# Moments taken two chunks ahead in a first layer and a Haar layer, with set-up placed behind the first moments

**Trace summary.** The page is one execution under the profiler, slowest core; times in us unless marked ns, Lnnn a source line. Parts: engine busy times, 40 slices in busy tenths (PEclk is TensorE's granted clock), DMA queues, the critical chain, the costliest instruction groups (busy, mean ns, idle before and its releaser), DMA issues. The chain is left out here.

```text
span 1306.6 us, 16809 instructions
## 1 busy us (share of the span) xinstructions
PE 1019.2 (78%) x4346; PEld 588.4 (45%) x4346; DVE 1010.9 (77%) x2454; ACT 626.0 (48%) x991; POOL 520.5 (40%) x433
## 2 busy tenths in 40 slices
PE   5599877887787888878786473536967869999996
PEld 4355533443443443434442211114855536666665
DVE  5543589989989889998988977864567779788863
ACT  0034657555555555565575464322414325555553
POOL 1101265655645545655656656541141022222200
PEclk9789988888889787887989675656956969999998
DMA  5000587986977786977879779952000000000000
GB/s 191 4 2 1 132 208 174 210 196 166 212 184 177 176 195 167 214 179 194 206 173 228 197 181 240 240 131 89 0 1 0 1 1 1 9 9 8 16 9 17
DMA packets 50759, 154.80 MB, mean 118 GB/s; under 512 B 10370, under 2 KB 12260, under 8 KB 50428
## 3 DMA queue, kind: packets, MB, share of 16 engines
q1 hardware_dynamic: 45904, 149.84, 47.7%
q10 hardware_dynamic: 4780, 4.13, 1.0%
HBM read 143.46 MB, written 10.49 MB: 118 GB/s over the span
## 5 line engine op out<-in xcount | busy, mean ns | idle before, releaser
L589 POOL TENSOR_TENSOR l1c_read<-l1c_state,l1c_c 128x512 f32<-128x512 f32 x256 | 328.0, 1283 | 312.7 <-DVE l1c_state L721 304.9
L721 DVE TENSOR_TENSOR_SCAN l1c_state<-l_dec_bank,l1c_inflow 128x512 f32<-128x512 f32 x256 | 310.5, 1213 | 32.1 <-ACT l_dec_bank L857 31.9
L857 ACT ACTIVATE l_dec_bank<-l1c_lanes,l1c_a_neg 128x510 f32<-128x510 f32 x256 | 173.7, 685 | 143.3 <-DMA l1c_lanes<-scratch 73.5
L1051 PE MATMUL l_fy_bank<-w_l0f_w,l0f_hidden 128*128 128x128 f32 x1024 | 160.4, 305 | 60.1 <-DVE xt L739 60.0
L1051 PEld LDWEIGHTS l_fy_bank<-w_l0f_w,l0f_hidden 128*128 128x128 f32 x1024 | 141.3, 211 | 145.1 <-issue 87.5
L714 DVE TENSOR_TENSOR l1c_inflow<-l1c_lanes,l_b_bank 128x512 f32<-128x512 f32 x256 | 172.2, 673 | 28.3 <-DMA l1c_lanes<-scratch 20.3
L1043 PE MATMUL l_h_bank<-l0f_xc,w_l0f_w 128*128 128x512 f32 x256 | 157.6, 701 | 8.0 <-ACT l0f_hidden L875 8.0
L875 ACT ACTIVATE l0f_hidden<-l_h_bank,w_l0f_b 128x512 f32<-128x512 f32 x128 | 87.4, 682 | 118.1 <-PE l_h_bank L1043 117.5
L739 DVE SCALAR_TENSOR_TENSOR xt<-l_fy_bank,l0f_combine,xt 128x128 f32<-128x128 f32 (+1 forms) x256 | 75.7, 336 | 54.0 <-PE l_fy_bank L1051 53.8
L980 PE MATMUL l_y_bank<-l1c_read,l1c_fold 128*32 128x512 f32 x512 | 88.3, 770 | 31.7 <-POOL l1c_read L589 31.7
L1777 DVE SCALAR_TENSOR_TENSOR xt<-l_y_bank,l3c_combine,xt 128x128 f32<-128x128 f32 (+1 forms) x256 | 72.0, 344 | 41.4 <-PE l_y_bank L1950 40.0
(11 more groups left out here) (264 smaller groups left out, 1702.2 us busy)
## 6 DMA issues: line engine op xcount, KB each, us to landing
l1c_lanes<-scratch SPq DMA_DIRECT2D x256, 512.0 KB, 6.3
scratch<-l1c_delta SPq DMA_DIRECT2D x16, 512.0 KB, 3.1
xt<-in_x SPq DMA_DIRECT2D x8, 256.0 KB, 5.9
w_l0f_w<-in_l0f_w ACTq DMA_DIRECT2D x2, 1024.0 KB
out<-xt SPq DMA_DIRECT2D x8, 256.0 KB, 2.0
w_l3c_w<-in_l3c_w SPq DMA_DIRECT2D x3, 512.0 KB, 4.4
w_l1f_fc<-in_l1f_fc ACTq DMA_DIRECT2D x2, 256.0 KB, 2.7
w_l2c_fuse<-in_l2c_fuse SPq DMA_DIRECT2D x2, 256.0 KB, 2.9
```

The costliest lines, as they stand in the source:

```text
L589: nc.gpsimd.tensor_tensor(read[:, u % READS, :], state[:, u % STATES, :], c_all[:, group(u) % 2, :], ALU.mult).then_inc(read_done, 1)
L721: nc.vector.tensor_tensor_scan(state[:, u % STATES, :], dec_bank[u % 2][:], inflow[:, u % DEEP, :], 0.0, ALU.mult, ALU.add).then_inc(state ...
L857: nc.scalar.activation(images(dec_bank[u % 2][:]), images(lanes[:, u % RING, 0, :]), ACT.Exp, scale=a_neg[:, j:j + 1]).then_inc(decay_read ...
L1051: mm = nc.tensor.matmul(fy_bank[:, i * P:(i + 1) * P], hidden[:, (FT * e + f) % 4, i * P:(i + 1) * P], w["l0f_w2"][:, e, f, :], start=(f = ...
```

**Old kernel.**

- time, median of 3 runs: 1314.57 us (1314.57 to 1316.65)
- the profiled execution's own time: 1308.42 us
- its span: 1306.6 us
- mean granted clock of TensorE: 0.842
- busy, whole span: TensorE, VectorE, ScalarE, GpSimd: 78%, 77%, 48%, 40%
- first layer in the trace: 0 to about 46.5 us
- Haar layer in the trace: about 891.7 to 950.0 us

**Reference program.**

```python
# x: (16, 128, 16, 16) float32; eight sublayers, each with a residual
x = x + _L0_conv_ref(_ln_c(x), L0_conv_W, L0_conv_b)        # changed
t = _to_tokens(x)
t = t + _L0_ffn_ref(_ln_t(t), ...)
x = _from_tokens(t, x)
x = x + _L1_conv_ref(_ln_c(x), ...)
t = _to_tokens(x)
t = t + _L1_ffn_ref(_ln_t(t), fc1_w, fc1_b, fc2_w, fc2_b)   # changed
...                                                         # four more sublayers

def _ln_c(v, eps=1e-06):
    m = jnp.mean(v, axis=1, keepdims=True)
    s = jnp.var(v, axis=1, keepdims=True)
    return (v - m) / jnp.sqrt(s + eps)

def _L0_conv_ref(x, W, b):         # KERNEL = 3, DILATION = 2
    left_pad = DILATION * (K - 1)
    xp = jnp.pad(x, ((0, 0), (left_pad, 0), (0, 0), (0, 0)))
    taps = jnp.stack([jax.lax.dynamic_slice_in_dim(xp, k * DILATION, T, axis=1) for k in range(K)], axis=0)
    return jnp.einsum('kbtfc,fock->btfo', taps, W) + b

def _L1_ffn_ref(x, fc1_w, fc1_b, fc2_w, fc2_b):
    ll, lh, hl, hh = _haar_dwt2(x)             # sums and differences of 2 x 2 squares
    ll_up = _interp_linear_last(ll, c)
    h = jax.nn.gelu(jnp.einsum('bfc,hc->bfh', ll_up, fc1_w) + fc1_b, approximate=False)
    ll_new = jnp.einsum('bfh,oh->bfo', h, fc2_w) + fc2_b
    return _haar_idwt2(ll_new, lh, hl, hh)
```

**Patch.** In both stages VectorE gets a new order. The moments of chunks 0 and 1 are taken first; then step c normalises chunk c + 1 and takes the moments of chunk c + 2 before it adds what TensorE has finished. In the first layer VectorE's wait for the weights moves to just ahead of the first addition, the first use of the bias. In the Haar layer the wait for weights, the halved bias and the copy move behind the first two moments. The loop runs over steps 1 to 4, and steps 5 to 7 are written out. GpSimd, TensorE and ScalarE keep their programs.

`has(c, n)` is an existing helper that tells whether chunk c + n exists.

```diff
--- before.py
+++ after.py
@@ -158,6 +158,18 @@
     step(NC - 1, 1, False)
 
 
+def steps_ahead(eng, first, step):
+
+
+    first()
+    step(0, 0)
+    with eng.Fori(0, 2) as it:
+        for k in range(2):
+            step(2 * it + 1 + k, (1 + k) % 2)
+    for c in range(5, NC):
+        step(c, c % 2)
+
+
 def tile_of(core, c):
     return lambda i: core.xt[:, c * CT + i, :]
 
@@ -212,6 +224,8 @@
                     norm.normalise(ve, c, k, tile_of(core, c), lambda i: xn[:, k, i, PAD:], xn_ready)
 
                 def update(c, k):
+                    if isinstance(c, int) and c == 0:
+                        core.wait_weights(ve, "l0c")
                     ve.wait_ge(xn_ready, CT * c + CT)
                     ve.wait_ge(conv_ready, c + 1)
                     for h in range(2):
@@ -222,16 +236,17 @@
 
                 def first():
                     moments(0, 0)
+                    moments(1, 1)
                     normalise(0, 0)
 
-                def step(c, k, more):
-                    if more:
-                        moments(c + 1, 1 - k)
+                def step(c, k):
+                    if has(c, 1):
                         normalise(c + 1, 1 - k)
+                    if has(c, 2):
+                        moments(c + 2, k)
                     update(c, k)
 
-                core.wait_weights(ve, "l0c")
-                steps(ve, first, step)
+                steps_ahead(ve, first, step)
 
             @block.tensor
             def _(pe):
@@ -1159,10 +1174,11 @@
 
             @block.vector
             def _(ve):
-                core.wait_weights(ve, layer)
-                nc.vector.tensor_scalar(half_b2[:], fc2_b[:], 0.5, None, ALU.mult).then_inc(setup, 1)
-                ve.wait_ge(w_up_ready, 1)
-                nc.vector.tensor_copy(w_up[:], sums[:]).then_inc(setup, 1)
+                def set_up():
+                    core.wait_weights(ve, layer)
+                    nc.vector.tensor_scalar(half_b2[:], fc2_b[:], 0.5, None, ALU.mult).then_inc(setup, 1)
+                    ve.wait_ge(w_up_ready, 1)
+                    nc.vector.tensor_copy(w_up[:], sums[:]).then_inc(setup, 1)
 
                 def moments(c, k):
                     norm.moments_of(ve, c, k, tile_of(core, c))
@@ -1184,18 +1200,23 @@
                     nc.vector.tensor_tensor(chunk, chunk, turn[k][:].rearrange("p (t c) -> p t c", t=CT), ALU.add
                                             ).then_inc(x_done, 1)
 
-                def prepare(c, k):
-                    moments(c, k)
-                    normalise(c, k)
-                    add_input(c, k)
-
-                def step(c, k, more):
-                    if more:
-                        prepare(c + 1, 1 - k)
+                def first():
+                    moments(0, 0)
+                    moments(1, 1)
+                    set_up()
+                    normalise(0, 0)
+                    add_input(0, 0)
+
+                def step(c, k):
+                    if has(c, 1):
+                        normalise(c + 1, 1 - k)
+                        add_input(c + 1, 1 - k)
+                    if has(c, 2):
+                        moments(c + 2, k)
                     if not is_first(c):
                         add_change(c - 1, 1 - k)
 
-                steps(ve, lambda: prepare(0, 0), step)
+                steps_ahead(ve, first, step)
                 add_change(NC - 1, 1)
 
             @block.scalar
```

**Estimate beforehand.** First layer bound by a serial loop of VectorE and GpSimd, Haar layer's steady state by TensorE in a chain with ScalarE; gains of 8.8 + 1.7 = 10.5 us give 1304.0 us, range 1298 to 1309.

**Outcome.** Change in run time: -0.87%.

| | before | after |
|---|---|---|
| time, median of 6 runs each | 1316.33 us | 1304.7 us (1297.57 to 1308.68) |
| ratio, 95% interval | | 0.9913 [0.9889, 0.9938] |
| the profiled execution's own time | 1308.42 us | 1300.73 us |
| its span, mean granted clock | 1306.6 us, 0.842 | 1298.9 us, 0.842 |

The change made the kernel faster, by 11.6 us between the medians (the interval reaches from 8.2 to 14.6 us) and by 7.7 us between the two profiled executions. The spans were cut at four events on VectorE: the end of the last addition of the first layer, of the state-space layer's last addition, of the Haar layer's last addition, and the end of the span.

A forecast was written before the change was run, and what follows sets the result against it.

The forecast's parts named there:

- the earlier start: First layer: VectorE waits for the first chunk of x instead of 6.1 us for the bias; only about 0.6 us gained.
- the step that failed: First layer: root computed behind the update and next normalisation; period falls about 1.2 us to 3.4 us, set by VectorE.
- seven chunks at 1.2 us: First layer: seven chunks whose period falls by about 1.2 us each, counted as 8.3 us.
- 1.7 us from the set-up: Haar layer's start: two chunks' moments fill the time before the weights' copy; first pair sums near 897.0 instead of 898.77.
- unrolled tail: Steps written out behind the loop: no work added, only longer code; no time was given for it.
- The rival: First layer: TensorE at low clock throughout, 4.55 us a chunk, later clock unlucky too: 1315 us; chance of same time 0.08.
- the chunk that ran at a granted clock of 0.64: First layer: one chunk, TensorE busy 4.55 us in the profile before; it may stay bound by TensorE.

**Why the prediction was right.**

The forecast was 1304.0 us, 10.5 us faster, mostly from the first layer. The kernel ran at 1304.7 us against 1316.33 us, ratio 0.9913 [0.9889, 0.9938], and in a second set of runs at 0.9925 [0.9901, 0.9949], 9.9 us. The direction, the places and the size of the sum were right; in the first layer one term was too large and another too small. The two stages give 7.8 + 1.7 = 9.5 us, inside the 8.2 to 14.6 us of the first interval. That the median came within 0.7 us of the forecast is luck in part, since single runs of the kernel after lay between 1297.57 and 1308.68 us.

**The main cause.** In the first layer VectorE waited 1.2 us in each of 8 chunks for GpSimd's reciprocal root, 9.5 us in all; with the moments taken two chunks ahead it waited 1.4 us in all, and the period fell from 4.60 to 3.82 us. The layer ended at 39.2 us on average over four traces that have this change (38.77 to 39.71), and at 47.0 us over four that don't (46.34 to 47.64): 7.8 us. That the look-ahead did it, and not the earlier start, is shown by a kernel with the waits moved and the look-ahead left at one: its first layer ended at 46.00 us, with all 9.5 us of waits for the root back.

**The period of the first layer: the step that failed.** The prediction had the root computed "behind the update and the next normalisation", and a period of 3.4 us set by VectorE's own work. In the new step the normalisation of a chunk comes first, then the moments of the next one, then the addition; so the root asked for by those moments is wanted right after the addition, and only its 0.88 us cover the trip. There is no next normalisation in between, as that is the one that waits. Of 1.2 us, 0.2 to 0.4 us stay as waits, and the period came out at 3.82 us, 0.4 more than forecast. Over the four periods between the second and the sixth addition 3.47 us were gained, where 1.2 us a chunk would have made 4.8. With the moments ahead of the normalisation instead, no wait for the root was left and a period took 3.34 us; yet that layer ended at 38.83 us, as its first two additions came 0.8 and 1.2 us later and TensorE set the pace of the last two.

**What made up for it.** The prediction counted seven chunks at 1.2 us and no other term for the look-ahead. (Its 8.3 us for them and 0.6 us for the earlier start make 8.9; it took 8.8 and gave no term for the difference.) But taking moments ahead also moves one chunk's moments (1.5 us) from the end of the layer, where VectorE sets the pace, to its start, where it waits for TensorE: the additions of the sixth and the seventh chunk lie 2.30 us apart instead of 4.61. The last three additions, before:

```profile
37.86 0.87 DVE L219 SCALAR_TENSOR_TENSOR xt<-l0c_conv_bank,w_l0c_b,xt 128x256 f32 x2
...
42.47 0.87 DVE L219 SCALAR_TENSOR_TENSOR xt<-l0c_conv_bank,w_l0c_b,xt 128x256 f32 x2
45.57 0.88 DVE L219 SCALAR_TENSOR_TENSOR xt<-l0c_conv_bank,w_l0c_b,xt 128x256 f32<-128x256 f32 x2 [2.23 <-PE l0c_conv_bank L245]
```

And after:

```profile
32.48 0.88 DVE L233 SCALAR_TENSOR_TENSOR xt<-l0c_conv_bank,w_l0c_b,xt 128x256 f32<-128x256 f32 x2
...
34.78 0.87 DVE L233 SCALAR_TENSOR_TENSOR xt<-l0c_conv_bank,w_l0c_b,xt 128x256 f32<-128x256 f32 x2
37.89 0.88 DVE L233 SCALAR_TENSOR_TENSOR xt<-l0c_conv_bank,w_l0c_b,xt 128x256 f32<-128x256 f32 x2 [2.23 <-PE l0c_conv_bank L260]
```

The layer's 7.68 us are therefore 1.91 up to the second addition, 3.47 from there to the sixth, 2.31 from the sixth to the seventh, and nothing over the last. Forecast for the layer were 8.8 us, measured 7.7 to 7.8.

**The earlier start.** VectorE started 1.3 us earlier and TensorE 1.1 us, both more than the 0.6 us forecast, but not all of it reached the layer's end. TensorE's matmuls take up to 767 ns there against a median of 378 ns, and its first chunk ends at 13.8 to 14.7 us in the traces that start it at 9.0 to 9.3 us and at 14.4 to 16.0 us in those that start it at 10.1 to 10.4. With the start moved and the look-ahead left at one, the layer ended at 46.00 us against 47.0 on average over four traces (46.34 to 47.64): about 1 us, which is within what these traces differ by.

**The Haar layer.** Forecast 1.7 us from the set-up, and nothing from later chunks. The layer took 57.3 us on average over four traces with its change and 59.0 over three without it and without filler in that layer: 1.7 us. The prediction left the copy of the weights at its place and put the first pair sums (TensorE's sums of neighbouring tokens) about 2.8 us behind it. In the trace the copy came 0.8 us later in the stage, behind the second chunk's moments, and the pair sums 1.85 us behind the copy instead of 4.58: 1.9 us earlier in the stage. The two differences nearly cancel, so the sum was right with both of its parts off. The period stayed at 5.90 us, as forecast, with TensorE busy 5.43 of them. With the set-up moved behind one chunk's moments, and the moments left one chunk ahead, the layer took 56.75 us, so the second chunk ahead adds nothing there.

**Nothing lost elsewhere.** The prediction said that the unrolled tail "only lengthens code". In the whole change that held, 356.8 and 357.2 us behind the Haar layer against 356.6 and 357.6. It was luck in part: with only one of the two layers changed, VectorE stood still for 3.6 us in the last stage with its data ready, while the instruction queue moved two packets, and the part behind took 362 us. The first layer's change alone thus ran at 0.9976 [0.9944, 1.0009]; with 36 writes of filler ahead of the last loop it ran at 0.9918 [0.9889, 0.9947] and the part behind took 357.9 us. The Trainium skill, page "Runtime: NRT & Kernel Launch", section "Instruction fetch mechanics", says that a taken branch whose target is outside the two pages held forces a fetch before execution goes on. The stall sat in a loop, two packets of instructions moved in it, and it went away when the loop was shifted, which agrees. It is not proven: that 38 instructions of filler in the kernel before did not bring the stall is not explained, and the exact position was not found.

**The rival was not met.** A low clock in the whole first layer would have eaten the gain. The prediction feared for the chunk that ran at a granted clock of 0.64; in the five traces with the first layer's change the granted clock reads 1.00 in every stretch of that layer behind 9 us, and in the kernel after TensorE is busy 2.86 us for each chunk that starts behind 19 us, its time at the full clock. (The slow first matmuls, of up to 767 ns, do not show in that column.) In three of the five traces without that change the granted clock fell to about 0.5 for some us around 20 to 24 us, with TensorE idle for 2.3 us shortly before. In the kernel before, one period was longer for it by 0.2 us (4.79 against about 4.6), as VectorE set the pace. The other two had pauses of 2.3 and 1.9 us and no fall, so whether the change keeps the clock up is not shown. The fused stage between the two layers moved between 841.6 and 852.9 us over ten traces without following the change. That is enough to make two profiled executions differ by 7.7 us where the medians differ by 11.6. TensorE's busy time in this stage was 627.6 to 637.3 us in the five traces where it was shortest (up to 846.5 us) and 641.1 to 644.2 in the five where it was longest, at granted clocks of 0.81 to 0.82 and 0.80 to 0.81. So its length goes with TensorE's clock; that the clock causes it was not tested.

**What to carry to other kernels.**

When a stage waits for a short job on another engine, count what stands between asking and needing in the new order, instruction by instruction: "two chunks ahead" hid only what lay between the last moments and the next normalisation, 0.88 of 1.2 us, and with two lines swapped all was hidden. Then look at what sets the pace next, since with the lines swapped the layer still ended at 38.83 us. Work moved ahead pays more than the wait that it hides when it moves from a place where its engine sets the pace to one where that engine waits: one gap here shrank by 2.31 us, with a wait of 1.2 in it. After any edit that changes the length of an engine's program, compare the stages behind it too, since filler writes alone moved the part of this kernel behind them from 362.0 to 357.9 us.

**What the runs showed of the hardware.**

- With its data ready for 3.6 us, VectorE stood idle in a loop far behind the edit, and the profile put the idle time down to TensorE. Two instruction packets moved in that gap. It appeared in both kernels with one of the two layers changed, and not in those with neither or both changed, nor in the kernel with only the first layer changed and 36 filler writes, nor in the kernel before with 38.
- TensorE's first matmuls of the execution took up to 767 ns and the median of the layer is 378 ns, while the row of that stretch gives a granted clock of 1.00. Four fit into a microsecond at first and seven later (TensorE in the kernel after, one microsecond each: busy time and matmuls, granted clock, DMA share, GB/s):

```profile
11.00:12.00 1.00, 1.00 (x4) 1.00 0.98 400
12.00:13.00 1.00, 1.00 (x4) 1.00 1.00 418
14.00:15.00 1.00, 1.00 (x7) 1.00 1.08 451
```

  The durations are a factor of two apart, as the two levels of the clock are (1.2 and 2.4 GHz). So TensorE most likely ran at the low level there, and the column did not show it. The Trainium skill, page "TensorE: Matmul & The Clock Gate", section "What's actually happening", says that the default state is throttled and that activity releases it, which agrees with the durations.
- The same program timed against itself gave a ratio of 0.9973 [0.9941, 1.0005], and the fused stage, which is the same in all kernels here, took 841.6 to 852.9 us over the ten traces.
